# The final projection's input loaded as heads and tails, with part of it transposed straight into place

**Trace summary.** How to read it: one execution, slowest core, us unless ns; L and a number is a source line. 1 busy time by engine, 2 the same in 40 slices (tenths; PEclk the granted TensorE clock), 3 DMA queues, 4 the chain that set the end, 5 groups by cost and what they waited for, 6 DMA issues and landing times.

```text
span 951.7 us, 11026 instructions; the slowest of 8 cores (936.9 to 951.7 us)
## 1 busy us (share of the span) xinstructions
PE 709.7 (75%) x3266; PEld 323.8 (34%) x3266; DVE 810.7 (85%) x656; ACT 639.4 (67%) x559; POOL 265.3 (28%) x263
## 2 busy tenths in 40 slices
PE   0000468677887760999999999999999893579998
PEld 0000123233333220385444444444443341234443
DVE  5899998889989898999999999999999996483442
ACT  6986987797787975587787877777777752431111
POOL 3752011222112120013443434444444430111210
PEclk9999989789988885999999999999999997799999
DMA  9994467332133078695576768686868889989993
GB/s 203 184 252 135 125 116 150 34 34 21 13 34 33 1 229 168 182 264 135 163 194 166 207 164 210 166 188 163 198 173 248 208 225 220 275 194 285 313 287 109
DMA packets 215738, 158.63 MB, mean 167 GB/s; under 512 B 179824, under 2 KB 180592, under 8 KB 215680
## 3 DMA queue, kind: packets, MB, share of 16 engines
q1 hardware_dynamic: 178736, 110.39, 48.8%
q0 software_dynamic: 34640, 36.80, 17.2%
q10 hardware_dynamic: 2304, 10.75, 3.5%
HBM read 92.37 MB, written 36.70 MB: 136 GB/s over the span
## 4 chain that ended last, share of the span: by engine, by line
DVE 44%; issue 19%; ACT 14%; PE 11%; DMA 8%; SPq 3%; DVEq 1%; ACTq 0%; POOLq 0%
DVE QO L1203 12%; DVE AM L1181 11%; PE P L1240 10%; DVE RA L1193 5%; DMA xt<-x 3%; DVE At L691 2%; DVE kmax L360 2%; ACT BE L629 2%; ACT BE L627 2%; ACT BE L631 2%; DVE Bt L671 2%; ACT RG L619 2%; DMA hqT_d<-HT 2%; DMA XB<-wd 1%; DVE SA L1187 1%
## 5 line engine op out<-in xcount | busy, mean ns | idle before, releaser
L1067 PE MATMUL P<-wT,xqT 128*128 128x512 bf16 (+1 forms) x1536 | 306.5, 361 | 11.2 <-ACT sE L1113 6.6
L1067 PEld LDWEIGHTS P<-wT,xqT 128*128 128x128 bf16 x1536 | 149.4, 98 | 168.1 <-issue 16.8
L569 PE MATMUL P<-mix_k,wk 128*128 128x512 bf16 x256 | 73.1, 456 | 152.0 <-DVE mix_k L477 109.2
L1240 PE MATMUL P<-wdT,hqT 128*128 128x512 bf16 x704 | 159.4, 390 | 33.0 <-DMA hqT<-hqT_d 18.3
L1089 ACT ACTIVATE XB<-XB,big 128x2048 f32<-128x2048 uint16 (+2 forms) x56 | 110.5, 1973 | 80.8 <-DVE XB L1195 55.7
L1181 DVE TENSOR_REDUCE AM<-XB 128x128 f32<-128x2048 f32 (+2 forms) x56 | 125.5, 2242 | 10.9 <-DMA XB<-wd 10.9
L1203 DVE SCALAR_TENSOR_TENSOR QO<-QU,SA 128x2048 bf16<-128x2048 bf16 (+2 forms) x56 | 125.9, 2247 | 9.1 <-ACT QU L1094 9.1
L1195 DVE SCALAR_TENSOR_TENSOR XB<-XB,RA 128x2048 f32<-128x2048 f32 (+2 forms) x56 | 126.2, 2254 | 5.8
L1094 ACT ACTIVATE QU<-XB,nbig 128x2048 uint16<-128x2048 f32 (+2 forms) x56 | 110.4, 1972 | 8.2
L1006 POOL TENSOR_TENSOR XB<-GS,sE 128x768 f32<-128x768 f32 x44 | 79.9, 1815 | 120.1 <-DVE QO L1203 120.1
L1240 PEld LDWEIGHTS P<-wdT,hqT 128*128 128x128 bf16 x704 | 70.0, 100 | 122.4 <-issue 44.5
(11 more groups left out here) (121 smaller groups left out, 903.8 us busy)
## 6 DMA issues: line engine op xcount, KB each, us to landing
XB<-wg SPq DMA_DIRECT2D x22, 512.0 KB, 4.0
XB<-wu SPq DMA_DIRECT2D x22, 512.0 KB, 4.2
hqT_d<-HT POOLq DMA_DIRECT2D x44, 256.0 KB, 2.9
xt<-x SPq DMA_DIRECT2D x16, 512.0 KB, 9.5
s_d<-sR POOLq DMA_DIRECT2D x16, 512.0 KB, 6.1
XB<-wd SPq DMA_DIRECT2D x16, 512.0 KB, 4.6
xL<-x SPq DMA_DIRECT2D x32, 256.0 KB, 8.5
sL<-s_d POOLq DMA_DIRECT2D x32, 256.0 KB, 7.4
```

The source lines that it names most:

```text
L569: last = pe.matmul(ps[:, p_off + 512 * q:p_off + 512 * (q + 1)], wch[w][c % 2][:, 128 * j:128 * (j + 1)], mix[w][:, S * j + t_off + 512 * ...
L1067: last = pe.matmul(ps[:, 1024 * g + w * a:1024 * g + w * (a + 1)], xqT[:, D * (ti + a) + 128 * j:D * (ti + a) + 128 * (j + 1)], wT[n % 3][ ...
L1240: last = pe.matmul(bank(k), hqT[i][:, 128 * n:128 * (n + 1)], wdT[:, D * n + HF * q:D * n + HF * (q + 1)], start=(n == 0), stop=(n == NNC ...
```

**Timings so far.**

| what | value |
|---|---|
| profiled execution's own time | 952.78 us |
| its span, slowest core | 951.7 us (the eight: 936.9 to 951.7) |
| busy in the span | DVE 85%, PE 75%, ACT 67%, POOL 28% |
| L1240, products of the final projection | 704, 159.4 us busy, 33.0 us idle before |
| loads of hqT, ACT, 704 KB each | 10 in the stretch from 740 us, median 9.0 us to landing |
| loads of hqT, SyncE, 128 KB each | 6 in that stretch, median 6.7 us |
| transposes wdT<-QO, SyncE | 18 in that stretch, median 6.2 us |

**Computes.**

```python
xn = layernorm(x)                       # x: 2048 x 1024 per core
s  = recurrent(xn)                      # time mix, k, v, r, scan, norm, @ W_o.T
q  = fp4_quant_dequant                  # blocks of 16 along the last dimension
h  = silu(q(xn) @ q(w_gate).T) * (q(xn) @ q(w_up).T)    # 2048 x 2816
y  = q(h) @ q(w_down).T                                 # 2048 x 1024
out = x + s * silu(y)
```

**Patch.** The loads of h for tiles 6 to 15 are split in a head (columns 0 to 2303) and a tail (2304 to 2815), as tiles 0 to 5 were. ScalarE issues the heads, GpSimd the tails of 6 to 15. The last chunk of tiles 0 to 5 (units 36 to 38) is transposed straight into `hqT`, and is neither stored nor loaded. Semaphores are shared: tiles 13, 14 and 15 have one for their heads. The first four loads of x come after job 53 is stored, and four further buffers of x and s are filled once the last transposes have landed.

```diff
+    IN_PLACE = (36, 37, 38)
+
+    def stores_before(u):
+
+        return len([v for v in range(u % 2, u, 2) if v not in IN_PLACE])
+
     def outs(q):
 
-        return sum(16 * len(JOBS[i]) for i in range(q % 3, q + 1, 3))
+        return sum(16 * (len(JOBS[i]) + (JOBS[i][0][0] == "h" and JOBS[i][0][1] in IN_PLACE))
+                   for i in range(q % 3, q + 1, 3))
 
     def landed(eng, q):
 
@@ -842,10 +850,10 @@
     HF = D // 2
     STEPS = [(0, i) for i in range(NT)] + [(1, i) for i in reversed(range(NT))]
...
-    NSX, NFS = 4, 8
+    NSX, NFS = 8, 8
     nc.sbuf_base = base_xq
-    sL = [sb(f"sL{b}", [128, HF]) for b in range(NSX)]
-    xL = [sb(f"xL{b}", [128, HF]) for b in range(NSX)]
+    sL = [sb(f"sL{b}", [128, HF]) for b in range(4)]
+    xL = [sb(f"xL{b}", [128, HF]) for b in range(4)]
     FS = [sb(f"FS{b}", [128, HF]) for b in range(NFS)]
...
+    HA = (0, 0, 1, 1, 2, 2, 3, 3, 4, 5, 5, 6, 6, 7, 7, 7)
+    hA_in = [sem(f"hA_in{b}") for b in range(8)]
+    hB_in = {i: sem(f"hB_in{i}") for i in range(3, NT // 2)}
     s_in = [sem(f"s_in{b}") for b in range(NSX)]
     x_back = [sem(f"x_back{b}") for b in range(NSX)]
...
     def stored(eng, v):
 
         for k in (v - 1, v):
-            eng.wait_ge(hqT_out[k % 2], 16 * (k // 2 + 1))
+            eng.wait_ge(hqT_out[k % 2], 16 * stores_before(k + 2))
 
     def load_head(eng, i):
 
         stored(eng, 28 + i // 2)
-        eng.dma_start(hqT[i][:, 0:NA], hqT_d.ap()[i, :, 0:NA]).then_inc(hA_in[i], 16)
+        eng.dma_start(hqT[i][:, 0:NA], hqT_d.ap()[i, :, 0:NA]).then_inc(hA_in[HA[i]], 16)
 
     def load_tail(eng, i):
 
         stored(eng, 36 + i // 2)
-        eng.dma_start(hqT[i][:, NA:NF], hqT_d.ap()[i, :, NA:NF]).then_inc(hB_in[i], 16)
-
-    def load_whole(eng, i):
-
-        stored(eng, 36 + i // 2)
-        eng.dma_start(hqT[i][:, :], hqT_d.ap()[i, :, :]).then_inc(hA_in[i], 16)
+        eng.dma_start(hqT[i][:, NA:NF], hqT_d.ap()[i, :, NA:NF]).then_inc(hB_in[i // 2], 16)
...
+                elif part[1] in IN_PLACE:
+                    u = part[1]
+                    for a in range(2):
+                        i = 2 * (u - 36) + a
+                        if i == 5:
+                            for b in range(2):
+                                sp.wait_ge(s_out[b], 16 * (NT // 2))
+                        else:
+                            sp.wait_ge(gateup_done, last_unit[4] + 1)
+                        sp.dma_start(hqT[i][:, NA:NF].rearrange("p (m t) -> p m t", m=4),
+                                     src[:, 512 * a:512 * (a + 1)], transpose=True).then_inc(q_out[q % 3], 16)
                 else:
                     u = part[1]
                     if u >= 2:
-                        sp.wait_ge(hqT_out[u % 2], 16 * (u // 2))
+                        sp.wait_ge(hqT_out[u % 2], 16 * stores_before(u))
                     sp.dma_start(HT[u % 2][:, :].rearrange("p (m t) -> p m t", m=8), src,
                                  transpose=True).then_inc(q_out[q % 3], 16)
 
...
             if q + NXB < NJ:
                 load(q + NXB)
             store(q)
-            if NUJ - 4 <= q < NUJ - 1:
-                u = q - NUJ + 4 + 36
-                for i in (2 * (u - 36), 2 * (u - 36) + 1):
-                    load_tail(sp, i)
-            if q == NUJ - 1:
+            if q == NJ - 3:
                 sp.wait_ge(gateup_done, NU)
-                for k in range(NSX):
+                for k in range(4):
                     x_load(k)
+        for q in range(NJ - 3, NJ):
+            sp.wait_ge(q_out[q % 3], outs(q))
+        for k in range(4, NSX):
+            x_load(k)
         for k in range(NSTEP):
             out_store(k)
             if k + NSX < NSTEP:
...
                                OP.mult).then_inc(hp_ready, 1)
             if u + 2 in sums_before:
                 s_stores(sums_before[u + 2][1])
-            if u >= 3:
+            if u >= 3 and u - 3 not in IN_PLACE:
                 store_h(u - 3)
         for u in range(NU - 3, NU):
             store_h(u)
+            for i in (2 * (u - 38), 2 * (u - 38) + 1):
+                load_tail(pool, i)
+        load_tail(pool, 12)
         for b in range(2):
             pool.wait_ge(s_out[b], 16 * (NT // 2))
-        pool.wait_ge(gateup_done, NU)
-        for k in range(NSX):
+        for k in range(4):
             s_load(k)
-        for k in range(NSX, NSTEP):
+        pool.wait_ge(rounded, NJ)
+        for i in (13, 14, 15):
+            load_tail(pool, i)
+        for q in range(NJ - 3, NJ):
+            pool.wait_ge(q_out[q % 3], outs(q))
+        for k in range(4, NSTEP):
             s_load(k)
 
     def store_h(u):
...
                             act.wait_ge(s_out[0], 16 * (NT // 2))
                             act.wait_ge(s_out[1], 16 * (NT // 2))
                         load_head(act, i)
-            if u == NU - 2:
-                act.wait_ge(gateup_done, NU)
-                load_whole(act, 6)
-                load_whole(act, 7)
+            if u == NU - 3:
+                for i in (6, 7, 8):
+                    act.wait_ge(gateup_done, NU)
+                    load_head(act, i)
             if u == NU - 1:
-                act.wait_ge(hp_ready, 2 * NU)
-                load_whole(act, 8)
-                load_whole(act, 9)
+                for i in (9, 10, 11, 12):
+                    act.wait_ge(hp_ready, 2 * NU)
+                    load_head(act, i)
             rounds(q_of_unit[u])
         k = 0
         for q in range(NUJ, NJ):
-            if q == NUJ:
-                load_whole(act, 10)
-                load_whole(act, 11)
-            if q == NUJ + 1:
-                load_whole(act, 12)
             for _ in range(EVACS.get(q, 0)):
                 final_silu(k)
                 k += 1
             rounds(q)
         act.wait_ge(rounded, NJ)
         for i in (13, 14, 15):
-            load_whole(act, i)
+            load_head(act, i)
         for k in range(k, NSTEP):
             final_silu(k)
 
...
             if k >= 8 and n0 == 0:
                 pe.wait_ge(f_ready, k - 7)
             if n0 == 0:
-                pe.wait_ge(hA_in[i], 16)
+                pe.wait_ge(hA_in[HA[i]], 16 * HA.count(HA[i]))
             if n1 == NNC and i < 6:
-                pe.wait_ge(hB_in[i], 16)
+                landed(pe, q_of_unit[36 + i // 2])
+            elif n1 == NNC:
+                pe.wait_ge(hB_in[i // 2], 32)
             for n in range(n0, n1):
                 last = pe.matmul(bank(k), hqT[i][:, 128 * n:128 * (n + 1)],
                                  wdT[:, D * n + HF * q:D * n + HF * (q + 1)],
```

More of the change, by code:

```diff
@@ L754, in build_nc @@
     QO = [sb(f"QO{b}", [128, 2048], BF16) for b in range(3)]
+    end_qo = nc.sbuf_base
     HT = [sb(f"HT{b}", [128, 1024], BF16) for b in range(2)]
@@ L862, in build_nc @@
     assert nc.sbuf_base <= end_xb
-    hA_in = [sem(f"hA_in{b}") for b in range(NT)]
-    hB_in = [sem(f"hB_in{b}") for b in range(6)]
+    nc.sbuf_base = end_xb
+    sL += [sb(f"sL{b}", [128, HF]) for b in range(4, NSX)]
+    xL += [sb(f"xL{b}", [128, HF]) for b in range(4, NSX)]
+    assert nc.sbuf_base <= end_qo
+    HA = (0, 0, 1, 1, 2, 2, 3, 3, 4, 5, 5, 6, 6, 7, 7, 7)
+    hA_in = [sem(f"hA_in{b}") for b in range(8)]
+    hB_in = {i: sem(f"hB_in{i}") for i in range(3, NT // 2)}
     s_in = [sem(f"s_in{b}") for b in range(NSX)]
```

**Forecast.** TensorE's final projection was taken to set the end: at most 15 us from starting tile 13 earlier, less 3 us for shared semaphores, leaves 12 us; tile 13 near 843, the 92 us run unchanged, 943.5 us, range 935 to 952.

**Outcome.** Run time went up by 0.65%.

The changed kernel takes 959.95 us (median of 8 runs, lowest 954.74) against 954.74 us of the kernel before (8 runs, lowest 952.88). The ratio is 1.0065 with a 95% interval of 1.0035 to 1.0095: about 6 us slower, where 12 us faster were forecast. The medians hold a few executions of over 1000 us on either side; the ratio leaves them out.

The account below looks back on a forecast made before the run.

Parts of the forecast that it names:

- the earlier start of tile 8: TensorE's final projection: tile 8 was estimated to start at 812 to 815 us instead of 824.27.
- A gain must come from an earlier start of tile 13: Final projection: TensorE runs gapless for 91.98 us from tile 13 at 855.18 us, so only starting that earlier gains.
- ScalarE's two waits (17 us) go: Before two roundings ScalarE waits 11.55 and 5.43 us; heads need only old stores, so both waits vanish.
- The x loads leave the way of wd: A load of wd takes 13.86 us while x and s are fetched; later x loads no longer hinder it.
- Perhaps 3 us given back: Shared semaphores make tiles 12 and 13 wait, overlapping tile 13's load and tile 12's products: perhaps 3 us lost.
- The run of 92 us stays, as does the clock: End of the final projection: the gapless run of 418 products keeps its 92 us and its clock.
- the way to no gain: Transposes keep DMA queues full, heads of 13 to 15 land late, late x and s delay sums: 959 us.
- 14.95 us that a store of h took: SyncE's wait for one store of h, counted among the transfers that delay the last rounding.
- The DMA share of 1.13: Share given for the time when a load of wd takes 13.86 us while x and s are fetched.
- 1.5 MB at 227 GB/s: Three stores and six tail loads dropped ahead of the last rounding: some 1.5 MB, about 6 us.

**Why the prediction was wrong.**

The forecast was 943.5 us, 12 us faster; measured were 959.95 us against 954.74, ratio 1.0065 (1.0035 to 1.0095). Two terms of its sum failed: the earlier start of tile 8 that was to bring the 12 us didn't come, and the run of products behind it, taken as fixed, grew by 6.8 us in the mean of the cores.

**The main cause of the loss is the eight buffers of x and s.** With the change's shared semaphores separated the kernel stayed at 1.0059 (1.0030 to 1.0088) of the kernel before. With x and s back in four buffers on top of that, still loaded late, and without the waits for the last transposes ahead of their later loads, it came to 0.9979 (0.9956 to 1.0003): 0.8% less, each against the kernel before on its own chip, with intervals that don't meet. And the eight late buffers put into the kernel before, with the semaphores of its first eight tiles shared in pairs, made it 1.0144 (1.0065 to 1.0222). The way is seen in the traces. SyncE issues the x loads and the stores of out. With eight x buffers a store lands after 16 to 17 us, with four after 8. ScalarE needs the store to have landed before it refills an FS buffer (a result waiting to be stored), and TensorE needs ScalarE for a free bank. The loads of s, issued by GpSimd, land after 8.3 us with eight buffers and 7.1 with four, and from 850 to 920 us the slowest core's DMA engines moved 300 GB/s with eight and 308 with four. So the engines as a whole aren't slower; the line on SyncE's queue is twice as long. An estimate from the counts and landing times of these 70 us has 12 transfers of SyncE in flight with eight buffers (28 loads of 16.2 us and 25 stores of 16.7) and 6 with four (26 of 8.2 and 26 of 7.7). The Trainium skill (DMA: Bandwidth & Descriptors, "Queues, rings and completion order") says that a DMA engine consumes the descriptors of one ring in order and takes turns between rings, by which a store stands behind all x loads ahead of it and only takes turns with those of s. These landing times agree.

**"A gain must come from an earlier start of tile 13": failed as the rule of the kernel.** It was read from the slowest core of one execution, which waited 5.33 us ahead of tile 13. In five of the eight cores TensorE ran 528 products from tile 8 on without a gap, so the start of tile 8 set the end. The last rounding of the quantising jobs did come 5.5 us earlier in the mean (840.2 to 834.7 us), and most of this couldn't be used.

**"ScalarE's two waits (17 us) go": they went, and tile 8 didn't move.** It was estimated to start at 812 to 815 us, and started at 820.7 us in the mean, as before (820.5; 820.03 in the slowest core, 824.27 in that of the kernel before). The waits of 11.55 and 5.43 us were those of the slowest core; in the mean the line of quantising jobs lost 4.2 us there (from job 52 to job 53 it took 12.4 us before and 8.2 after). And these 4.2 us were paid back ahead of job 52: the heads of tiles 6 to 8 are issued a unit earlier, a transpose beside them takes 12.49 us in the slowest core, GpSimd waits for these transposes ahead of its last product of h (25.8 us after the projection's first product instead of 18.8, mean), and job 50 is scaled 3.7 us later. Job 53 is scaled 57.2 us after the first product in both kernels, and ScalarE gives back the first bank right behind rounding it, so tile 8 starts when it did. With these heads issued one unit later job 50 was on time, but job 52 was 2.8 us later than in the change, and the ratio was 1.0095. In a stretch whose DMA share is 1.1 both places that were tried cost the transposes beside them. Moving the loads out of ScalarE's way moved the wait.

**"The x loads leave the way of wd" (the weights of the last jobs): right, with these heads and tails.** With x late the last rounding ends at 831 to 836 us, with x early at 841 us. With the loads of h as in the kernel before, x late moved it by 1.3 us only (840.2 to 838.9).

**"Perhaps 3 us given back" by the shared semaphores: right in size, wrong in weight.** The wait for h after tile 8 rose by 2.9 us in the mean (1.2 to 4.1), and to 12.87 us in the slowest core. With semaphores of their own for the heads of tiles 13 to 15 and for the tails of 12 and 13 it fell to 0.4 us, but the ratio hardly moved (1.0065 and 1.0059), and the wait for ScalarE grew from 1.8 to 3.2 us.

**"The run of 92 us stays, as does the clock": this step failed, and made a loss where tile 8 had only missed a gain.** In the kernel before it was a run of products without a gap, and its stores landed after 8 us. After the change the 528 products from tile 8 on (the last 418 of them are that run) took 6.8 us longer in the mean: 2.9 us more waiting for h, 1.8 us waiting for ScalarE, and 2.1 us in the products themselves. These run at a lower granted clock for a while after a wait: 0.50 (1.2 GHz) for 4 us in the slowest core behind its wait of 12.87 us. The change touched the stores without a line of diff on them. The forecast named x and s late, with a time of 959 us, as the way to no gain, but its range of 935 to 952 us left that out, and it looked for the delay in the sums. VectorE did wait for s, 16.3 us in the mean of the cores where it had been 0.7, but that isn't what held TensorE: the chain of the slowest core goes through the store of the third result, whose sum began at 841.65 us. SyncE, held by the last transposes, issued it at 864.78 us, and it took 19.09 us to land.

Three smaller readings were off and don't carry the outcome. Of the 14.95 us that a store of h took, SyncE stood still for under 3, since it was issuing loads until 801.99 us. The DMA share of 1.13 is that of 800 to 820 us, while the load of wd began at 818.86 us; from 818 to 833 us the share was 1.02. And 1.5 MB at 227 GB/s are nearly 7 us, not 6.

What stays open: whether the heads and tails, the issue by GpSimd or the tiles turned in place make the small loss that is left when x and s are as before and the semaphores are separate (1.0041, 1.0011 to 1.0071). These three weren't taken apart. Nor was the burst itself: a version with eight buffers that issues the first four stores ahead of the second four x loads wasn't run.

**What to carry to other kernels.**

Prefetch depth isn't free when the loads share a queue with the stores that free your output buffers: here twice the buffers was twice the landing time of each store for the same GB/s, and the stall showed two engines away. Four buffers were enough here and eight cost 0.8%; whether eight would do on another queue than the stores wasn't run. And before pricing a wait, look at the same wait in all cores: the slowest core of one execution showed 17 us of ScalarE waits and a gap ahead of tile 13, and most cores had no such gap.

**What was unexpected of the hardware.**

- With x loads eight deep, loads and stores on SyncE's queue took 17.3 us to land and loads of the same 256 KB on GpSimd's queue 9.3 us, in the same 70 us; with four, 8.2, 7.7 and 7.1 us. By their counts and landing times an estimated 12 transfers were in flight on SyncE's queue and 4 on GpSimd's in the first case. The Trainium skill (DMA: Bandwidth & Descriptors, "Issuing engines are not separate DMA queues") says that issuing from several engines saves only the sequencer's time. No run here tests that for throughput; for the time until one transfer lands, the measurement decides, and the queue mattered by a factor of nearly two.
- Transposes by DMA suffered from loads issued beside them: one took 12.49 us to land behind three head loads of 576 KB that were issued 1.2 us earlier, where the median of its kind was 6.2 us in the kernel before. Such loads moved by one unit delayed the next job's instead.
